# Local attention's weights laid out as four heads by 32 keys, each block of v spread once

### Which function is being tuned?

```python
def local_attention(q, k, v):
    w = WINDOW; nw = n // w                      # 32; 16 windows in 512 tokens
    bq, bk, bv = (t.reshape(b, h, nw, w, d) for t in (q, k, v))
    def look(t):                                 # the window before, then the own one: 64 keys
        p = jnp.pad(t, ((0, 0), (0, 0), (1, 0), (0, 0), (0, 0)))
        return jnp.concatenate([p[:, :, :nw], p[:, :, 1:]], axis=3)
    bk2, bv2 = (look(bk), look(bv))
    sim = jnp.einsum('bhwie,bhwje->bhwij', bq, bk2) * QK_SCALE
    sim = jnp.where(mask, -jnp.finfo(sim.dtype).max, sim)
    attn = jax.nn.softmax(sim, -1)
    return jnp.einsum('bhwij,bhwje->bhwie', attn, bv2).reshape(b, h, n, d)

for i in range(DEPTH):                           # 6
    x = attn_layer(shift_tokens(x), Wqkv[i], q_scale[i], k_scale[i], Wo[i]) + x
    x = ffn_layer(shift_tokens(x), ln_g[i], ln_b[i], W1[i], b1[i], W2[i], b2[i]) + x
```

### What was edited?

The 1,024 columns of scores and weights were ordered by head and then key (16 heads by 64 keys). They are now ordered by half (8 heads each, one PSUM bank), part (the window before, the own one), head, and key (32). A block of 128 transposed weights so holds four heads by 32 keys of one window, and each window's v is laid out once (four heads by 32 rows, 512 columns) in a `v_win` of four tiles; "z" reads the window before from the preceding block, and for a batch's first window it leaves out that part. `v_held`, the carried transfers and their semaphores go. SyncE now makes 16 transfers of 32 rows by 2 KB for a tile, and begins them when "z" of tile n-3 is ready (GpSimd now adds 3). VectorE's two reductions and the division, and GpSimd's subtraction, become two instructions each, one for a half; the mask is spread over the columns once at the start and added in one instruction. The first attention's folding of v's weights writes the heads in the new order.

```diff
+
+        return u * 256 + 256 * (d + 1)
+
+    def bank_of(tensor, b):
+
+        return tensor[:, b * 512:(b + 1) * 512].rearrange("p (s h k) -> p s h k", s=2, h=HEADS // 2)
+
+    def heads_first(tensor, b):
+
+        return tensor[:, b * 512:(b + 1) * 512].rearrange("p (s h k) -> p h s k", s=2, h=HEADS // 2)
+
+    def per_head(tensor, b):
+
+        half = tensor[:, b * (HEADS // 2):(b + 1) * (HEADS // 2)]
+        return half.unsqueeze(1).unsqueeze(3).to_broadcast([P, 2, HEADS // 2, WIN])
 
...
-        v_win = sb("v_win", [P, 2, WPT, INNER])
-        v_held = sb("v_held", [P, INNER])
+        v_win = sb("v_win", [P, TILES, WPT, INNER // 2])
+        masks = sb("masks", [P, 2, 512])
...
                     for kind in ("v0", "v1"):
                         sp.wait_ge(taken[kind], tiles_done(u, 0, t))
-                    if t < TILES - 1:
-
-                        d, carried = ((-1, 3), (-1, 2), (0, 1))[t]
-                        if alive(u, d):
-                            sp.sem_inc(filled, 1)
-                            sp.wait_ge(carry_in[carried % 2], carry_count(u, d, carried))
-                        for a in range(2):
-                            sp.dma_start(v_held[held_rows(t, a), :], v_tok[P - WIN:P, par, a, :]).then_inc(held_in[par], 16)
                     sp.wait_ge(ready["z"], tiles_done(u, 0, t))
-
-                    if t:
-                        sp.sem_inc(filled, 1)
-                        sp.wait_ge(held_in[1 - par], held_count(u, 0, t - 1))
-                        for a in range(2):
-                            sp.dma_start(v_win[a * 2 * WIN:a * 2 * WIN + WIN, par, 0, :], v_held[held_rows(t - 1, a), :])\
-                              .then_inc(carry_in[par], 16)
-                    for a in range(2):
-                        rows = slice(a * 2 * WIN, (a + 1) * 2 * WIN)
-                        for g in range(1, WPT):
-                            sp.dma_start(v_win[rows, par, g, :], v_tok[(g - 1) * WIN:(g + 1) * WIN, par, a, :])\
-                              .then_inc(win_in[par], 16)
-                        sp.dma_start(v_win[a * 2 * WIN + WIN:(a + 1) * 2 * WIN, par, 0, :], v_tok[0:WIN, par, a, :])\
-                          .then_inc(win_in[par], 16)
+                    for g in range(WPT):
+                        for h in range(4):
+                            sp.dma_start(v_win[h * WIN:(h + 1) * WIN, t, g, :],
+                                         v_tok[g * WIN:(g + 1) * WIN, par, h // 2, h % 2 * 512:h % 2 * 512 + 512])\
+                              .then_inc(win_in[t], 16)
...
                                 for c in range(IC):
                                     for g in range(WPT):
                                         key = index * P + g * WIN
+                                        half = out[g * WIN:(g + 1) * WIN, c // 4 * 512:c // 4 * 512 + 512].rearrange("p (s x) -> p s x", s=2)
                                         last = pe.matmul(
-                                            out[g * WIN:(g + 1) * WIN, c * P:(c + 1) * P],
+                                            half[:, :, c % 4 * 2 * WIN:(c % 4 + 1) * 2 * WIN],
                                             qT[:, par, c * P + g * WIN:c * P + (g + 1) * WIN],
-                                            k_bd[:, c, :, key:key + 2 * WIN], start=True, stop=True)
+                                            k_bd[:, c, :, key:key + 2 * WIN].rearrange("p a (s k) -> p s a k", s=2),
+                                            start=True, stop=True)
                             elif kind == "z":
 
                                 pe.wait_ge(taken["pt"], tiles_done(u, d, index))
-                                pe.wait_ge(win_in[par], spread_count(u, d, index))
-                                if index:
-                                    pe.wait_ge(carry_in[par], carry_count(u, d, index))
-                                for c in range(IC):
-                                    for g in range(WPT):
-                                        last = pe.matmul(
-                                            out[g * WIN:(g + 1) * WIN, 0:P],
-                                            probT[:, c * P + g * WIN:c * P + (g + 1) * WIN],
-                                            v_win[:, par, g, c * P:(c + 1) * P], start=(c == 0), stop=(c == IC - 1))
+                                pe.wait_ge(win_in[index], spread_count(u, d))
+                                for s_part in (1, 0):
+                                    for c in range(4):
+                                        chunk = c // 2 * 4 + s_part * 2 + c % 2
+                                        for g in range(WPT):
+                                            t_win, g_win = divmod(index * WPT + g - 1 + s_part, WPT)
+                                            if t_win < 0:
+                                                continue
+                                            last = pe.matmul(
+                                                out[g * WIN:(g + 1) * WIN, 0:P],
+                                                probT[:, chunk * P + g * WIN:chunk * P + (g + 1) * WIN],
+                                                v_win[:, t_win, g_win, c * P:(c + 1) * P], start=(s_part == 1 and c == 0),
+                                                stop=(c == 3 and (s_part == 0 or index * WPT + g == 0)))
...
-                                act.wait_ge(win_in[t % 2], spread_count(u, d2, t2))
-                                if t2 < TILES - 1:
-                                    act.wait_ge(held_in[t2 % 2], held_count(u, d2, t2))
+                                act.wait_ge(win_in[t2], spread_count(u, d2))
...
-                                act.wait_ge(ready["z"], n - 2)
+                                act.wait_ge(ready["z"], n - 1)
...
-                            act.wait_ge(ready["z"], n - 1)
+                            act.wait_ge(ready["z"], n)
...
-                            dve.tensor_tensor(scores, slot_of("sim", d1, t1).rearrange("p (h k) -> p h k", h=HEADS),
-                                              mask[0 if t1 == 0 else 1].unsqueeze(1).to_broadcast([P, HEADS, 2 * WIN]),
+                            dve.tensor_tensor(s[:, t1 % 2, :].rearrange("p (b x) -> p b x", b=2),
+                                              slot_of("sim", d1, t1).rearrange("p (b x) -> p b x", b=2),
+                                              masks[:, t1 > 0, :].unsqueeze(1).to_broadcast([P, 2, 512]),
                                               ALU.add).then_inc(taken["sim"], 1)
                         if alive(u, d2):
 
                             dve.wait_ge(ready["ex"], n - 2)
-                            weights = slot_of("ex", d2, t2).rearrange("p (h k) -> p h k", h=HEADS)
-                            dve.tensor_reduce(den[:, t2 % 2, 0, :], weights, AX.X, ALU.add).then_inc(den_ready, 1)
+                            weights = slot_of("ex", d2, t2)
+                            for b in range(2):
+                                last = dve.tensor_reduce(den[:, t2 % 2, 0, b * 8:b * 8 + 8], heads_first(weights, b), AX.XY, ALU.add)
+                            last.then_inc(den_ready, 1)
                             dve.wait_ge(den_ready, 2 * (n - 2) - 1)
                             dve.reciprocal(den[:, t2 % 2, 1, :], den[:, t2 % 2, 0, :]).then_inc(den_ready, 1)
                             dve.wait_ge(den_ready, 2 * (n - 2))
-                            dve.tensor_tensor(s[:, t2 % 2, :].rearrange("p (h k) -> p h k", h=HEADS), weights,
-                                              den[:, t2 % 2, 1, :].unsqueeze(2).to_broadcast([P, HEADS, 2 * WIN]),
-                                              ALU.mult).then_inc(taken["ex"], 1)
+                            for b in range(2):
+                                last = dve.tensor_tensor(bank_of(s[:, t2 % 2, :], b), bank_of(weights, b),
+                                                         per_head(den[:, t2 % 2, 1, :], b), ALU.mult)
+                            last.then_inc(taken["ex"], 1)
                         if t == 1 and alive(u, -2):
                             gate(0)
                             gate(1)
@@ -785,7 +779,9 @@
                         if alive(u, d1):
 
                             dve.wait_ge(taken["sim"], n - 1)
-                            dve.tensor_reduce(mx[:, t1 % 2, :], scores, AX.X, ALU.max).then_inc(max_ready, 1)
+                            for b in range(2):
+                                last = dve.tensor_reduce(mx[:, t1 % 2, b * 8:b * 8 + 8], heads_first(s[:, t1 % 2, :], b), AX.XY, ALU.max)
+                            last.then_inc(max_ready, 1)
                         if t == 2 and alive(u, 1):
                             remainder_half(u, 1, 0)
                         if t == 1 and alive(u, -2):
@@ -816,10 +812,7 @@
             @block.gpsimd
             def _(pool):
 
...
-                for a in range(2):
```

(29 more changed lines are left out.)

### Where does the old version spend its time?

The page is one execution under the profiler, slowest core; times in us unless marked ns, Lnnn a source line. Parts: engine busy times, 40 slices in busy tenths (PEclk is TensorE's granted clock), DMA queues, the critical chain, the costliest instruction groups (busy, mean ns, idle before and its releaser), DMA issues. The chain is left out here.

```text
span 4059.3 us, 104487 instructions
## 1 busy us (share of the span) xinstructions
PE 3598.6 (89%) x39260; PEld 2658.4 (65%) x39260; DVE 3208.4 (79%) x4352; ACT 2604.8 (64%) x3817; POOL 2756.6 (68%) x2238
## 2 busy tenths in 40 slices
PE   6988888689998999989999989999899998999995
PEld 4666666467666667666766666667576666666663
DVE  5556556588897889887888888888798887888883
ACT  3555555467766676766776767677567676767763
POOL 2344343477777787777777777777677777777772
PEclk9999999799999999999999999999899999999997
DMA  1222220366666666676666676666766667666663
GB/s 47 73 75 90 72 99 16 102 146 133 139 132 164 133 148 134 133 170 133 138 137 132 133 175 139 132 132 142 166 134 137 132 134 174 133 139 134 143 136 88
DMA packets 172730, 512.39 MB, mean 126 GB/s; under 512 B 36862, under 2 KB 56444, under 8 KB 166396
## 3 DMA queue, kind: packets, MB, share of 16 engines
q1 hardware_dynamic: 172668, 511.58, 55.4%
HBM read 51.11 MB, written 32.51 MB: 21 GB/s over the span
## 5 line engine op out<-in xcount | busy, mean ns | idle before, releaser
L460 PE MATMUL st_ps<-st_wqkv,st_xs 128*128 128x512 f32 x4608 | 1273.3, 412 | 99.7 <-DMA st_wqkv<-wqkv_parts 56.3
L835 POOL TENSOR_TENSOR st_qk_rot<-st_qk_rot,st_qk_sq 128x1024 f32<-128x1024 f32 x384 | 912.4, 2381 | 568.4 <-DVE st_qk_sq L737 568.4
L460 PEld LDWEIGHTS st_ps<-st_wqkv,st_xs 128*128 128x128 f32 x4608 | 815.7, 190 | 336.9 <-issue 194.0
L855 POOL TENSOR_TENSOR st_qk_rot<-st_qk_rot,st_rn 128x1024 f32<-128x1024 f32 x384 | 731.2, 1925 | 15.0
L598 ACT ACTIVATE st_v_tok<-st_ps 128x1024 f32<-128x1024 f32 x384 | 389.9, 1015 | 248.5 <-DMA st_v_win<-st_v_tok 244.2
L719 DVE TENSOR_REDUCE st_nt<-st_qk_sq 128x16 f32<-128x1024 f32 x384 | 465.6, 1212 | 78.1 <-ACT st_qk_sq L571 58.1
L737 DVE TENSOR_TENSOR st_qk_sq<-st_ps,st_rot 128x512 f32<-128x512 f32 x768 | 490.0, 678 | 0.0
L723 DVE TENSOR_TENSOR st_qk_rot<-st_ps,st_rot 128x1024 f32<-128x1024 f32 x384 | 467.9, 1219 | 7.5 <-PE st_ps L475 1.6
L500 PE MATMUL st_ps<-st_v_win,st_probT 128*32 128x128 f32 x12288 | 376.1, 274 | 90.1 <-ACT st_v_tok L598 86.7
L1531 DVE TENSOR_REDUCE at_nmx<-at_s 128x1 f32<-128x512 f32 (+3 forms) x512 | 236.7, 485 | 255.1 <-PE at_s L1144 253.8
L500 PEld LDWEIGHTS st_ps<-st_v_win,st_probT 128*32 128x32 f32 x12288 | 325.1, 110 | 165.0 <-issue 155.9
(11 more groups left out here) (149 smaller groups left out, 6154.7 us busy)
## 6 DMA issues: line engine op xcount, KB each, us to landing
st_v_win<-st_v_tok SPq DMA_DIRECT2D x1152, 256.0 KB, 4.6
st_v_win<-st_v_tok SPq DMA_DIRECT2D x384, 128.0 KB, 4.8
st_v_held<-st_v_tok SPq DMA_DIRECT2D x288, 128.0 KB, 4.1
st_v_win<-st_v_held SPq DMA_DIRECT2D x288, 128.0 KB, 2.3
st_wqkv<-wqkv_parts SPq DMA_DIRECT2D x24, 1024.0 KB, 8.5
wqkv_parts<-at_w_parts SPq DMA_DIRECT2D x12, 1024.0 KB, 4.4
wqkv_parts<-at_fold_parts SPq DMA_DIRECT2D x12, 1024.0 KB, 4.6
at_w_raw<-in_wqkv SPq DMA_DIRECT2D x18, 512.0 KB, 5.5
```

The source lines that it names most:

```text
L460: last = pe.matmul(out[:, c * 512:(c + 1) * 512], xs[:, x_part, t * P:(t + 1) * P], wqkv[:, PROJ.index(kind), w_part, c * 512:(c + 1) * 51 ...
L835: pool.tensor_tensor(qk_rot[:, cols], qk_rot[:, cols], qk_sq[:, cols], ALU.add).then_inc(rot_done[a], 1)
L855: pool.tensor_tensor(view, view, rn[:, par, heads_of(a)].unsqueeze(2).to_broadcast([P, HEADS, DH]), ALU.mult).then_inc(normed[a], 1)
```

### How long did it take before?

| | |
|---|---|
| time, median of three (us) | 4051.28 |
| lowest and highest (us) | 4048.12, 4060.52 |
| the profiled execution's own time (us) | 4061.07 |
| its span (us) | 4059.3 |
| PE busy | 3598.6 us, 89% |
| DVE busy | 3208.4 us, 79% |
| ACT busy | 2604.8 us, 64% |
| POOL busy | 2756.6 us, 68% |
| TensorE's granted clock, mean | 0.974 |
| DMA | 512.39 MB, 172730 packets, 55.4% of 16 engines |

### Faster or slower?

Faster: a run takes 3.7% less time than it did.

The changed kernel takes 3900.4 us, median of four runs (3892.5 to 3909.4), against 4051.16 us before: a ratio of 0.9625, 95% interval 0.9599 to 0.9651. The profiled execution spans 3890.7 us, where it was 4059.3 us; the first is the shortest of its kernel's runs and the second is longer than all four timed runs of the kernel before, so the two profiles differ by 168.6 us and the medians by 151 us.

What follows compares the result with a forecast made beforehand. The prediction took TensorE and VectorE to share the limit, kept from being full by v's late transfers. It summed -86.7 - 35 + 38 = -84 us, 4051 to 3967 us, 8 times in 10 between 3890 and 4040 us.

Steps and rivals of the forecast that it cites:

- Direction: Whole kernel: faster by over 0.3%, chance 0.83; within 0.3%, 0.05; slower by over 0.3%, 0.12.
- ScalarE's 244.2 us of waiting: ScalarE's copy of v, waiting for `v_win`'s transfers out of `v_tok`: all 244.2 us were expected to vanish.
- TensorE's wait for the copy, 86.7 us: TensorE's "z", waiting for ScalarE's copy of v: 86.7 us expected to vanish, counted in full as gain.
- VectorE's 160.5 us of idle time: VectorE's denominators, waiting for ScalarE's late exponential: most of 160.5 us expected to vanish, not entered in the sum.
- The weights, 35 us: Projections waiting for the next layer's weights in SyncE's queue: about 35 of 56.3 us expected to go.
- The price of the splits, 38 us: VectorE's three splits on 192 tiles, 0.13 us each: about 76 us of work, half of it, 38 us, on the path.
- the prediction's other end: VectorE's strided reductions and doubly broadcast division run slow, adding 0.8 us a tile, about 154 us: 4085 us; slower had 0.12.
- The count of TensorE's matmuls: TensorE was expected to do the same count of matmuls as before, with no term in the sum.
- The sum: Whole kernel: -86.7 - 35 + 38 = -84 us, from 4051 to 3967 us.

### Why the prediction came out as it did

**The main cause.** TensorE, the fullest engine, was held back by SyncE's queue in two places, and the change removed the first and nearly all of the second. First, the transfers of v had to land before ScalarE could write v into its two-tile buffer again, and "z" waited for the bank that this copy empties: a loop of 12.2 + 3.2 = 15.4 us (measured: 15.4 and 15.6 us) in two of four tiles, which TensorE now does in 14.0 and 15.1 us. Second, the next layer's weights were asked for behind those transfers. With the first wait alone taken away, at unchanged bytes and layout (the transfers read constants, so that the copy need not wait for them), the kernel took 3953 us (ratio 0.9759); with the second taken away as well (the weights asked for ahead of the third tile's transfers of v), 3886 us (0.9582). The changed kernel took 3900 us (0.9625).

**Direction and the first wait: right.** The prediction read from ScalarE's 244.2 us of waiting that the transfers came too late, and from the code that they would start a step earlier. In the changed kernel this wait is gone.

**TensorE's wait for the copy, 86.7 us: right in size.** "z" now waits 4.0 us in all, and none of it for the copy. Taking this wait away alone moved the time by 98 us.

**VectorE's 160.5 us of idle time: right to leave it out of the sum.** It fell to 2.7 us, and to 2.6 us in the kernel in which nothing but the copy's wait was taken away: it was the shadow of the same late copy.

**The weights, 35 us: sized too small.** The prediction put 35 us of a 56.3 us wait for the next layer's weights as won. The wait fell by 49.7 us, to 6.6. Its price is higher than its length: where the copy's wait was already gone and 50.4 us of waiting for weights were left, asking for the weights earlier gave 67 us, of which 60 us lie in the five units with a change of layer (75.5 us to 63.6). Part of the difference is TensorE's clock. Before the change, at a layer's end (length; PE, PEld, DVE, ACT, POOL busy; clock, DMA, GB/s):

```profile
2356.00:2366.00 10.00, 0.41 (x2) 0.41 (x2) 5.15 (x8) 2.14 (x3) 4.95 (x3) 0.69 1.04 285
2366.00:2370.00 4.00, 4.00 (x14) 3.14 (x13) 0.00 (x0) 0.00 (x0) 0.00 (x0) 0.50 0.32 131
```

After 9.6 us of idling TensorE had a granted clock of 0.50, 1.2 GHz, in the next 4 us; the six matmuls of v0 took 2.90 us where they take 1.65 us otherwise, and the eight transposes behind them 1.87 us for 1.06. The 2.90 us came back at all five changes of layer, before and with the copy's wait alone taken away. About 1.3 to 2.1 us at each of five is an estimate of 6 to 10 us for the half clock. In the changed kernel the wait at such an end is 1.3 us, and the clock stays:

```profile
2262.00:2272.00 10.00, 8.60 (x94) 7.03 (x97) 9.51 (x14) 6.87 (x9) 7.80 (x6) 1.00 0.90 289
```

The Trainium skill, in "TensorE: Matmul & The Clock Gate", Part 1 on the HAM clock gate, has an idle or cold state at 1.2 GHz and a busy or warm one at 2.4 GHz; the two stretches agree with it.

**The price of the splits, 38 us: the step that failed.** The prediction began with TensorE and VectorE sharing the limit, reckoned 76 us of new work for VectorE, and put half of it on the path because VectorE is nearly as full as TensorE. Both halves of that missed, the size of the work and the share of it on the path. The work was 35 us: putting the reductions, the division and the subtraction back into one instruction each took VectorE's busy time from 3275.5 to 3240.3 us. A split costs 0.06 us and not 0.13, because two instructions in a row overlap by some 0.08 us, which twice the mean duration of one (678 ns) leaves out. And the work was not on the path: the kernel without the splits took 3892 us against 3900 us, with intervals that can't be told apart. TensorE was busy 524.1 us of 550 with the splits and 525.0 without them; it sets the pace alone. Nor did the instructions on strided parts run slow, as the prediction's other end had feared.

**The count of TensorE's matmuls: not the same, and without effect.** "z" leaves out the window before for each batch's first window, 11,904 matmuls for 12,288. A tile with 56 of them took 1.96 us and one with 64 took 1.95 us.

**The sum.** -84 us was forecast and -151 us measured: the direction and the two waits were right, the size a little over half. The steps from kernel to kernel are -98 us for the first wait, -67 us for the second, and +14 us from there to the changed kernel, which make -151 us. The +14 us are what is left over: the splits (0 to 8 us), the 6.6 us of waiting for weights that remain, and the rest of the layout, not measured apart. The range of 3890 to 4040 us held the time, near its lower end.

**What the halved traffic did.** With half the bytes moved by the old kernel at the old start, the copy's wait vanished too (3921 us). So the change had two remedies for the first wait. Of the second, fewer bytes alone took 26 us of 56, and most of it needed the earlier start, which lets SyncE ask for the weights sooner: with the changed kernel's transfers begun a step later, TensorE waited 48.9 us for weights (6.6 us with the early start, 30.5 us in the old kernel with half the bytes), and the time was 3987 us; some 56 of these 87 us lie in the five units with a change of layer.

### What carries over to other kernels?

Look for closed loops: where a transfer's landing gates a copy and the copy's bank gates the work that starts the transfer, the loop's length, added up from the timeline, is the step's time, and every other step may be untouched by it. Two waits on the same queue don't add: moving the weights forward gave 14 us while other work still waited for the transfers that they pushed back, and 67 us once nothing did, so try an edit again after the wait that took back its gain is gone. And that an engine is nearly full doesn't put its added work on the path: here 35 us more on an engine busy 508 us of 550 couldn't be told from nothing. Reckon such work from busy time, not from the number of instructions times the mean duration of one.

### What did the hardware show that was not expected?

How long a transfer within SBUF took to land hung on what was in the queue with it, and not on its own size alone. It was 2.0 us at 64 KB in the changed kernel, and 1.9 to 2.1 us at 64 KB and 2.4 us at 128 KB in the kernel with half the bytes. In the kernel before 256 KB took 4.6 us; 128 KB took 4.8 us where they stood behind such a transfer and 2.3 us where they were issued first:

```profile
st_v_win<-st_v_tok SPq DMA_DIRECT2D x1152, 256.0 KB, 4.6
st_v_win<-st_v_tok SPq DMA_DIRECT2D x384, 128.0 KB, 4.8
...
st_v_win<-st_v_held SPq DMA_DIRECT2D x288, 128.0 KB, 2.3
```

The Trainium skill, in "DMA: Bandwidth & Descriptors", in the anatomy of one DMA on GpSimd's path, has a fixed cost of about 2.0 us and bytes over 436 GB/s beside it; the 64 KB transfers, here on SyncE's queue, agree with it, while for 256 KB it would be an estimate of 2.6 us, and the trace's 4.6 us stands against that, in a queue that always held other transfers.

The subtraction that forms the rounding remainder of x (VectorE, 128x256, two inputs from SBUF) took 722 to 2001 ns in the changed kernel's stack, with a mean of 1289 ns over the run, where it was 1033 before and 862 in the changed kernel with the later start. Its 96 instructions are 25 of the 67 us by which VectorE is busy longer in the changed kernel (3275.5 for 3208.4); the splits are 35 of them. The one that started at 2022.51 us and took 1.98 us ran beside a GpSimd instruction on SBUF. The Trainium skill, in "GPSIMD Engine Reference", Specifications, says that GpSimd shares its SBUF interfaces with VectorE and that they contend when a VectorE instruction has two SBUF inputs; the long instruction agrees with it, but no run here isolated it.
